# Attention on fp32r halves in two halves of TensorE's rows, sums through DRAM, output projection partly in the last unit

## The chip, the cores and the metric

One NeuronCore of a Trainium2 chip runs the whole program. The metric is the device time of one execution in microseconds, here the median of three runs.

## The reference

The program is a small transformer stack over 4 sequences of 1024 tokens with 128 features, in fp32. Six blocks follow each other, each behind a layer norm and with a residual: token mixing, attention, token mixing again, a mixture of eight experts with a shared one, a linear recurrence, the mixture again. The change lies in attention:

```python
q = (x @ w_q).reshape(B, S, 16, 8).transpose(0, 2, 1, 3)   # 16 heads of 8 features
k = (x @ w_k).reshape(B, S, 4, 8).transpose(0, 2, 1, 3)    # 4 key heads, each for 4 query heads
...
q, k = _apply_rope(q), _apply_rope(k)
scores = jnp.einsum('bhqd,bhkd->bhqk', q, k) * scale
attn = jax.nn.softmax(scores, axis=-1)
out = jnp.einsum('bhqk,bhkd->bhqd', attn, v)
return out.transpose(0, 2, 1, 3).reshape(B, S, D_MODEL) @ w_o
```

## The kernel before, in words

The stages of the program (`macaron_kernel`) run one after another, each a block in which every engine has its own instruction list and the order is written by hand; engines wait for one another by semaphores. Attention takes three stages.

`project_stage` (L427) normalizes and turns the tokens in 8 chunks of 512, forms queries, keys and values with fp32 matmuls and rotates them. The fp32 queries and keys are then split into three bf16 parts (`PARTS` = 3, L354): ScalarE rounds to the first part, VectorE takes the rest, ScalarE rounds again, GpSimd takes the last rest. The parts go to DRAM (`store_queries`, `store_keys`). So that all nine products of parts come from one matmul, `Units.load` (L395) reads them back with repetitions: 3 x 3 x 8 = 72 rows of queries and 72 of keys.

`attention_stage` (L601) works in 16 units: one sequence and one key head, so four query heads with 1024 queries and 1024 keys. A unit has two halves of 512 queries, a half has eight key tiles (kt) of 128 keys. Everything is done twice. Pass 1 (`pass1`, L716) has queries on the output partitions and all 1024 keys along them; VectorE takes the maximum over the keys (`take_maximum`, L816). The maxima of a half are transposed by PE, negated and split in two bf16 parts, and SP writes them as two further rows (`put_maxima`) into the queries of the second pass, which has 74 rows. Scores of pass 2 (`scores`, L740) have keys on partitions; ScalarE takes the exponential (L890), and `values` (L750) multiplies with the values and a column of ones, four heads in four column groups of 32, summing over the eight kt. VectorE copies the sums (L842), PE turns them (`turn_sums`, L761), VectorE divides by the sum of weights (L848, L851).

Pass 1 runs one unit ahead: the half of unit u holds, kt by kt, two scores, the values of the kt before, two more scores and two tiles of pass 1 of unit u + 1 (four matmuls). This order is the list of PE in `half_unit`:

```python
for kt in range(KT):
    ...
    scores(i, n, half, kt, 0)
    scores(i, n, half, kt, 1)
    ...
        values(i, n, half, kt - 1)
    ...
        scores(i, n, half, kt, 2)
        scores(i, n, half, kt, 3)
    if more:
        pass1(i, n + 1, half, 2 * kt)
        pass1(i, n + 1, half, 2 * kt + 1)
```

Scores have two banks of PSUM, in the last unit four, as pass 1's banks are free there. SP issues the loads of the next units and the maxima. `attention_out_stage` (L896) gathers eight chunks with ScalarE, turns them, multiplies by w_o and adds to x, then takes the statistics of the next norm (`chunk_sums`, L218). `recycle_stage` clears semaphores.

Of the kernel before, what the change touches and what calls it, by code (L numbers as in the profile page):

```python
# [125 lines left out]
def recycle_stage(k):  # L126


    nc = k.nc
    numbers = sorted(sem.num for sem in k.used)  # L130
    with nc.Block() as block:
        @block.sync
        def _(sp):
            sp.sem_clear(range(numbers[0], numbers[-1] + 1))
    assert numbers == list(range(numbers[0], numbers[-1] + 1)), numbers
    for sem in k.used:
        nc.release_semaphore(sem)
    k.used.clear()
# [215 lines left out]
PARTS = 3  # L354
SPLIT = PARTS * PARTS * HD
AUG = SPLIT + 2
VW = 32
# [18 lines left out]
class Units:  # L376

    LOADS = 2 * PARTS

    BUFFERS, QUAD = 4, 4  # L380

    def __init__(self, k, ctx, qd, kd):
        self.qd, self.kd = qd, kd
        self.q_parts = [k.sb(f"q_parts{c}", [P, PARTS, CH], BF16, ctx) for c in range(self.BUFFERS)]
        self.k_parts = k.sb("k_parts", [P, PARTS, CH], BF16, ctx)
# [3 lines left out]
        self.q1 = [k.sb(f"q1{j}", [SPLIT, 2, G, CH], BF16, ctx) for j in range(2)]  # L389
        self.k1 = [k.sb(f"k1{j}", [SPLIT, T], BF16, ctx) for j in range(2)]  # L390
        self.q2 = [k.sb(f"q2{j}", [AUG, 2, G, CH], BF16, ctx) for j in range(2)]
        self.k2 = [k.sb(f"k2{j}", [AUG, T], BF16, ctx) for j in range(2)]
        self.q1_in, self.q2_in = ([k.sem(f"{n}{j}") for j in range(2)] for n in ("q1_in", "q2_in"))

    def load(self, sp, q, kk, sem, u):  # L395

        unit_q, unit_k = self.qd[ds(u, 1), :, :, :, :, :], self.kd[ds(u, 1), :, :, :]
        for a in range(PARTS):
            rows = slice(a * HD * PARTS, (a + 1) * HD * PARTS)
            sp.dma_start(kk[rows, :], unit_k.rearrange("u d i t -> (u d i) t")).then_inc(sem, 16)  # L400

            sp.dma_start(q[rows, :, :, :], unit_q[:, :, a, :, :, :].rearrange("u d (b h) r t -> (u d) b (h r t)", b=1)
                         .to_broadcast([HD, PARTS, G * T])).then_inc(sem, 16)
# [16 lines left out]
    def load1(self, sp, u, j):  # L420
        self.load(sp, self.q1[j], self.k1[j], self.q1_in[j], u)

    def load2(self, sp, u, j):
        self.load(sp, self.q2[j], self.k2[j], self.q2_in[j], u)


def project_stage(k, w, units):  # L427
# [7 lines left out]
    s = {n: k.sem(n) for n in ("xn_ready turned xt_ready q_ready q_turned q_rotated q_split1 q_rest q_split2 q_split3 "  # L435
                               "k_ready k_turned k_rotated k_split1 k_rest k_split2 k_split3 v_ready v_copied v_filled "
# [1225 lines left out]
```

## Time and profile before

| | |
|---|---|
| median of 3 runs | 1635.24 us (1632.47 to 1635.45) |
| the profiled execution's own time | 1635.16 us |
| its span | 1633.4 us |
| busy: PE, VectorE, ScalarE, GpSimd | 1413.8, 1085.0, 893.8, 342.3 us |
| first and last copy of attention's sums | 185.9 and 901.3 us |
| maxima (L816), busy | 603.1 us |
| exponentials (L890), busy | 538.4 us |

PE is TensorE's matmuls and PEld its weight loads, DVE is VectorE, ACT is ScalarE, POOL is GpSimd, SP is the queue that issues the DMAs. Busy times are of the one profiled execution. A row of a group ends with the idle time of the engine just ahead of its instructions and with what ended it.

### The profile page before, as it was taken

What the parts mean: (1) busy time and instruction counts of PE and PEld (TensorE: products, weight loads), DVE (VectorE), ACT (ScalarE), POOL (GpSimd) and SP (SyncE); (2) the same over time, 40 slices, a digit from 0 to 9 for tenths busy, and PEclk for the clock granted to TensorE, in tenths of its full rate; (3) what the DMA queues carried; (4) which work ended last, traced back from release to release, by engine and by line L of the source; (5) the groups of instructions that cost most, each with busy time, mean ns of one, the idle gap of its engine ahead of it and who ended that gap; (6) DMA issues with size and microseconds to landing.
All of it is one profiled execution on the core that took longest, in us unless ns stands there. A gap on an engine that the chain in (4) does not pass through costs nothing. (4 is left out here: it accounts for less than half of the span.)

```text
span 1633.4 us, 28910 instructions
## 1 busy us (share of the span) xinstructions
PE 1413.8 (87%) x8120; PEld 759.1 (46%) x8121; DVE 1085.0 (66%) x1904; ACT 893.8 (55%) x1989; POOL 342.3 (21%) x343
## 2 busy tenths in 40 slices
PE   4778999999999999999999677949996587769991
PEld 3431333333333333333332465639995374469991
DVE  4879788888888888888883485415553765235552
ACT  5430677777777777777778653315453532135550
POOL 2240000000000000000000012754443205734444
PEclk9885999999999999999999786979998678979996
DMA  7623011111001111110100000122221201122215
GB/s 229 254 77 94 19 38 38 37 36 36 16 21 36 37 37 37 36 30 14 30 19 1 1 1 17 53 58 62 59 61 48 76 1 40 53 62 60 60 52 158
DMA packets 65985, 85.33 MB, mean 52 GB/s; under 512 B 13794, under 2 KB 54120, under 8 KB 63232
## 3 DMA queue, kind: packets, MB, share of 16 engines
q1 hardware_dynamic: 57216, 67.59, 14.2%
q0 software_dynamic: 8704, 16.93, 3.1%
q8 instruction: 34, 0.56, 0.1%
q14 instruction: 31, 0.25, 0.1%
HBM read 51.68 MB, written 33.57 MB: 52 GB/s over the span
## 5 line engine op out<-in xcount | busy, mean ns | idle before, releaser
L816 DVE TENSOR_REDUCE attend_maxima<-attend_s 128x1 f32<-128x1024 f32 x512 | 603.1, 1220 | 100.1 <-PE attend_s L724 99.1
L890 ACT ACTIVATE attend_weights<-attend_st 128x512 f32<-128x512 f32 x992 | 538.4, 594 | 227.7 <-PE attend_st L740 227.7
L740 PE MATMUL attend_st<-mix_q,mix_k 74*128 74x512 bf16 x992 | 309.8, 387 | 0.3 <-ACT attend_weights L890 0.3
L724 PE MATMUL attend_s<-mix_k,mix_q 72*128 72x512 bf16 x1024 | 281.5, 396 | 12.8 <-SPq L63 7.9
L750 PE MATMUL attend_pv<-attend_weights,attend_v 128*32 128x512 f32 x2048 | 274.5, 608 | 0.6 <-ACT attend_weights L890 0.6
L740 PEld LDWEIGHTS attend_st<-mix_q,mix_k 74*128 74x128 bf16 x992 | 77.5, 97 | 311.1 <-ACT attend_weights L890 280.2
L1362 POOL DMA_INDIRECT results<-moe_y,moe_index x144 | 141.5, 983 | 186.4 <-DVE moe_y L1178 180.2
L724 PEld LDWEIGHTS attend_s<-mix_k,mix_q 72*128 72x128 bf16 x1024 | 98.1, 99 | 154.6 <-DVE attend_maxima L816 31.7
L1161 DVE TENSOR_TENSOR moe_hidden<-moe_silu,moe_up 128x352 f32<-128x352 f32 x144 | 75.1, 521 | 124.8 <-ACT moe_silu L1329 117.0
L705 POOL COPY attend_v<-mix_values 128x256 f32 (+1 forms) x16 | 6.4, 400 | 699.7 <-PE attend_pv L750 697.4
L1329 ACT ACTIVATE moe_silu<-moe_gate 128x352 f32<-128x352 f32 x144 | 66.8, 464 | 149.9 <-PE moe_up L1262 149.9
L1285 PE MATMUL moe_down<-w_down,moe_ht 128*128 (+1 forms) x864 | 121.0, 276 | 0.1
L1285 PEld LDWEIGHTS moe_down<-w_down,moe_ht 128*128 128x128 f32 (+1 forms) x864 | 107.7, 191 | 1.4 <-issue 0.7
L1303 ACT ACTIVATE moe_sh_silu<-moe_gate 128x512 f32<-128x512 f32 (+1 forms) x48 | 28.4, 596 | 103.9 <-PE moe_up L1199 103.9
L1168 DVE TENSOR_TENSOR moe_xt_lower<-moe_turn,moe_xt_upper 128x128 fp32r<-128x128 f32 x144 | 42.0, 292 | 64.4 <-ACT moe_xt_upper L1341 58.1
L1354 POOL DMA_INDIRECT slots<-recur_moe_rows,recur_moe_slot x64 | 61.3, 958 | 98.3 <-DVE recur_moe_slot L1134 79.1
L1071 DVE TENSOR_TENSOR moe_sh_hidden<-moe_sh_silu,moe_up 128x512 f32<-128x512 f32 (+1 forms) x48 | 32.7, 685 | 70.3 <-ACT moe_sh_silu L1303 70.3
L1354 POOL DMA_INDIRECT slots<-mix_moe_rows,mix_moe_slot x64 | 63.5, 991 | 70.7 <-DVE mix_moe_slot L1134 51.5
L1279 PE MATMUL moe_turn<-ident,moe_rows 128*128 128x128 f32 x144 | 40.4, 280 | 43.2 <-DMA moe_rows<-slots 41.6
L1273 PE MATMUL moe_ht<-ident,moe_hidden 128*128 128x128 f32 (+1 forms) x432 | 71.5, 274 | 2.8 <-issue 2.0
L750 PEld LDWEIGHTS attend_pv<-attend_weights,attend_v 128*32 128x32 f32 x2048 | 40.4, 108 | 68.6 <-issue 67.1
L1341 ACT ACTIVATE moe_xt_upper<-moe_turn 128x128 fp32r<-128x128 f32 x144 | 40.4, 280 | 51.2 <-PE moe_turn L1279 51.2
(219 smaller groups left out, 1931.7 us busy)
## 6 DMA issues: line engine op xcount, KB each, us to landing
mix_q<-query_parts SPq DMA_DIRECT2D x96, 192.0 KB
slots<-filler SPq DMA_DIRECT2D x16, 585.0 KB, 15.9
moe_rows<-slots SPq DMA_DIRECT2D x144, 65.0 KB, 1.8
mix_k<-key_parts SPq DMA_DIRECT2D x96, 48.0 KB
recur_both<-results SPq DMA_DIRECT2D x4, 1024.0 KB, 9.6
output_both<-results SPq DMA_DIRECT2D x4, 1024.0 KB, 9.6
query_parts<-mix_q_parts SPq DMA_DIRECT2D x24, 128.0 KB, 2.3
results<-moe_y,moe_index POOLq DMA_INDIRECT x144
```

Source lines behind the costliest of these rows:

```text
L724: last = pe.matmul(s1_ps[m % 2][:, j * CH:(j + 1) * CH], q1[n % 2][:, half, r, t * P:(t + 1) * P], k1[n % 2][:, j * CH:(j + 1) * CH], star ...
L740: pe.matmul(bank, k2[n % 2][:, kt * P:(kt + 1) * P], q2[n % 2][:, half, r, :], start=True, stop=True).then_inc(s["st_full"], 1)
L750: last = pe.matmul(pv_ps[r * 32:(r + 1) * 32, :], v2[n % 2][:, kt, :], weights[kt % 2][:, r, :], start=(kt == 0), stop=(kt == KT - 1))
L816: dve.reduce_max(maxima[n % 2][:, half, m % G, m // G:m // G + 1], s1_ps[m % 2][:, :], AX.X)\
L890: act.activation(weights[kt % 2][:, r, :], score_bank(i, n, m * 4 + r)[0], ACT.Exp, scale=SCALE)\
L1161: dve.tensor_tensor(hidden[j % 2][:, :], silu[j % 2][:, :], up_ps[j % 2][:, 0:F], ALU.mult)\
L1168: dve.tensor_tensor(xt_lower[q][:, :], turn_ps[:, 0:P], xt_upper[q][:, :].bitcast(F32), ALU.subtract)\
L1273: last = pe.transpose(ex_ht_ps[0:width, h, :], hidden[(j - 1) % 2][:, first:first + width], k.ident[:, :])
L1285: last = pe.matmul(down_ps[j % 2][:, 0:D], ht[j % 2][0:width, h, :], w["down"][0:width, ds(e, 1), h, :].rearrange("p a f -> p (a f)"), sta ...
L1329: act.activation(silu[j % 2][:, :], gate_ps[j % 2][:, 0:F], ACT.Silu).then_inc(x["ex_silu_done"], 1)
L1354: pool.indirect_dma_start(slots[:, :], bass.IndirectOffsetOnAxis(m["slot"][c][:, n:n + 1], 0), m["rows"][c][:, n, :], None).then_inc(scatt ...
L1362: pool.indirect_dma_start(results[:, :], bass.IndirectOffsetOnAxis(index[j][:, :], 0), y[j][:, :], None, bounds_check=B * T * CHOICES - 1, ...
```

## The change

Queries and keys are split into two fp32r parts (`PARTS` = 2), so four products of parts take 4 x 8 = 32 rows, and with two rows for the maximum 34 (`AUG`). The operands lie twice in the buffers, on partitions 0 to 33 and 64 to 97 (`SIDE` = 64). In pass 1 the two matmuls of a tile take one half of the keys each, one on each side (`fill`); in pass 2 heads alternate between the sides (`place`, `head`). In a kt, scores and tiles of pass 1 are interleaved. Scores have three banks, in the last unit too. The rows for the maximum in the keys and pass 1's operands are loaded once, as constants, by SP.

The maxima are split before they are transposed (VectorE, at the head of a half) and copied by ScalarE; the transposed maxima share the bank of the values. ScalarE copies the sums, SP sends them to DRAM as features by tokens (`send`), and they are neither transposed nor divided there. In the last unit SP loads chunks 0 to 5 back, VectorE inverts the sums of weights, PE spreads the inverses over the features of a head by a matmul with a 0/1 table (`widen`), VectorE multiplies (`normalize`), PE projects (`project`), one such PE operation in each of 12 kt, and VectorE adds and takes the statistics. The output stage does the same for chunks 6 and 7. The split in the projection stage is one rounding (ScalarE) and one subtraction (GpSimd for queries, VectorE for keys). Temporary buffers of that stage lie in `k.attended`, and `recycle_stage` clears semaphores in runs of numbers.

```diff
-PARTS = 3
+PARTS = 2
 SPLIT = PARTS * PARTS * HD
 AUG = SPLIT + 2
+SIDE = 64
+PAIRS = G // 2
+ROWS = SIDE + AUG
...
-        self.q1 = [k.sb(f"q1{j}", [SPLIT, 2, G, CH], BF16, ctx) for j in range(2)]
-        self.k1 = [k.sb(f"k1{j}", [SPLIT, T], BF16, ctx) for j in range(2)]
...
+        self.q1 = [k.sb(f"q1{j}", [ROWS, 2, G, CH], F32R, ctx) for j in range(2)]
+        self.k1 = [k.sb(f"k1{j}", [ROWS, CH], F32R, ctx) for j in range(2)]
+        self.q2 = [k.sb(f"q2{j}", [ROWS, 2, G // PAIRS, CH], F32R, ctx) for j in range(2)]
+        self.k2 = [k.sb(f"k2{j}", [ROWS, T], F32R, ctx) for j in range(2)]
...
+    def load1(self, sp, u, j):
...
+        for side in range(2):
+            for a in range(PARTS):
+                rows = slice(side * SIDE + a * HD * PARTS, side * SIDE + (a + 1) * HD * PARTS)
+                sp.dma_start(self.k1[j][rows, :].bitcast(F32),
+                             unit_k[:, :, :, side * CH:(side + 1) * CH].rearrange("u d i t -> (u d i) t"))\
+                  .then_inc(self.q1_in[j], 16)
+                sp.dma_start(self.q1[j][rows, :, :, :].bitcast(F32),
...
+    def load2(self, sp, u, j):
...
+class Attended:
...
+    EARLY = CHUNKS - 2
...
+    def send(self, sp, o_sb, u, half, sent):
+        for g in range(G):
+            sp.dma_start(self.sums[ds(u, 1), g, :, half * CH:(half + 1) * CH].rearrange("u r t -> (u r) t"),
+                         o_sb[g * 32:g * 32 + HD + 1, :]).then_inc(sent, 16)
...
+    def invert(self, dve, tile, rows):
+        return dve.reciprocal(self.recip[tile][rows, :], self.dens[tile][rows, :])
+
+    def widen(self, pe, n, wide):
+        rows = slice(n % 4 * 32, n % 4 * 32 + H)
+        return pe.matmul(wide, self.spread[rows, :], self.recip[n // 4][rows, :], start=True, stop=True)
+
+    def normalize(self, dve, n, wide):
+        return dve.tensor_tensor(self.cols[n % 2], self.rows[:, n, :], wide, ALU.mult)
...
+        def place(r):
+
+            return slice(r % 2 * SIDE, r % 2 * SIDE + AUG), r // 2
...
+            def half_unit(i, n, half, before):
                 u = unit(i, n)
-                if exists(i, n + 2):
+                if half == 0 and not exists(i, n + 1):
+                    sp.wait_ge(s["dens_set"], nth(2))
+                    for j in range(2):
+                        sp.wait_ge(o_out[j], nth(SENT * HKV * attended.EARLY // 2))
+                    for c in range(attended.EARLY):
+                        attended.load(sp, c, rows_in)
+                if half == 1 and exists(i, n + 2):
 
                     sp.wait_ge(s["s1_full"], nth(u * 32 + 32))
                     units.load1(sp, u + 2, n % 2)
-                if exists(i, n + 1):
+                if half == 0 and exists(i, n + 1):
 
                     after(sp, s["pv_done"], u * 16)
                     units.load2(sp, u + 1, (n + 1) % 2)
...
+                if before:
+                    bn, bhalf = before
+                    sp.wait_ge(s["o_copied"], nth(unit(i, bn) * 2 + bhalf + 1))
+                    attended.send(sp, o_sb[bhalf], unit(i, bn), bhalf, o_out[bhalf])
+                if exists(*following(i, n, half)[:2]):
+                    put_maxima(*following(i, n, half))
...
+            def fill(n, half, m, into):
+
+                t, r = m // G, m % G
+                for side in range(2):
+                    rows = slice(side * SIDE, side * SIDE + AUG)
+                    last = pe.matmul(into[:, side * CH:(side + 1) * CH],
+                                     q1[n % 2][rows, half, head(r), t * P:(t + 1) * P],
+                                     k1[n % 2][rows, :], start=True, stop=True)
+                last.then_inc(s["s1_full"], 1)
...
+            def turn_maxima(i, n, half):
+
+                h = unit(i, n) * 2 + half
+                pe.wait_ge(s["m_split"], nth(h + 1))
+                after(pe, s["m_copied"], h)
+                after(pe, s["o_copied"], h - 1)
+                pe.transpose(maxima_ps, minus[:, :, :].rearrange("p a m -> p (a m)"), k.ident[:, :])\
+                  .then_inc(s["m_turned"], 1)
...
+                m = kt * 4 + r
+                rows, g = place(r)
+                back = (1, 0, 2)[m] if m < BANKS else BANKS - m - 1
+
+                after(pe, s["exp_done"], unit(i, n) * 64 + half * 32 - back)
+                pe.matmul(st_ps[m % BANKS][:, :], k2[n % 2][rows, kt * P:(kt + 1) * P],
+                          q2[n % 2][rows, half, g, :], start=True, stop=True).then_inc(s["st_full"], 1)
...
-                if kt == 0:
-
-                    after(pe, s["o_copied"], u * 2 + half)
+                if kt == 0 and exists(*following(i, n, half)[:2]):
+
+                    pe.wait_ge(s["m_copied"], nth(u * 2 + half + 2))
...
+            def between(i, n, half, kt, tile):
+
+                step = half * KT + kt
+                if exists(i, n + 1):
+                    pass1(i, n + 1, half, 2 * kt + tile)
+                elif tile == 1 and 1 <= step <= 2 * attended.EARLY:
+                    if step % 2:
+                        widen(step // 2)
+                    else:
+                        project(step // 2 - 1)
...
                     scores(i, n, half, kt, 0)
+                    between(i, n, half, kt, 0)
                     scores(i, n, half, kt, 1)
...
+                    scores(i, n, half, kt, 2)
+                    between(i, n, half, kt, 1)
+                    if kt == 1 and exists(*following(i, n, half)[:2]):
+                        turn_maxima(*following(i, n, half))
+                    scores(i, n, half, kt, 3)
                     if kt:
                         values(i, n, half, kt - 1)
                     elif before:
                         values(i, *before, KT - 1)
...
+            dve.wait_ge(rows_in, 16 * attended.LOADS * attended.EARLY)
+            attended.invert(dve, 0, slice(0, P)).then_inc(s["inverted"], 1)
+            attended.invert(dve, 1, slice(0, 64)).then_inc(s["inverted"], 1)
+            for c in range(attended.EARLY):
+                dve.wait_ge(s["wide_ready"], nth(c + 1))
+                after(dve, s["out_ready"], c - 1)
+                attended.normalize(dve, c, wide_ps[c % 2]).then_inc(s["cols_ready"], 1)
+                dve.wait_ge(s["out_ready"], nth(c + 1))
+                attended.add(k, dve, c, out_ps[c % 2]).then_inc(s["added"], 1)
+                chunk_sums(k, dve, s["added"], nth(c + 1), c)
...
+                        if kt == 1 and r == 0 and exists(*following(i, n, half)[:2]):
+                            copy_maxima(*following(i, n, half))
+                    if kt == 0 and before:
+                        copy_sums(i, *before)
```

## Rows read from the trace of the kernel before

**Rows 1.** The page's head: span, then busy us (share of the span) and instructions by engine.
```profile
span 1633.4 us, 28910 instructions
...
PE 1413.8 (87%) x8120; PEld 759.1 (46%) x8121; DVE 1085.0 (66%) x1904; ACT 893.8 (55%) x1989; POOL 342.3 (21%) x343
```

**Rows 2.** Windows: stretch, length, busy time (count) by engine, granted clock, DMA share, GB/s.
```profile
400.00:600.00 200.00, 200.00 (x1137) 63.28 (x1133) 172.13 (x179) 147.58 (x272) 1.60 (x4) 1.00 0.13 36
...
873.00:900.00 27.00, 26.60 (x169) 6.60 (x161) 1.80 (x5) 26.61 (x54) 0.00 (x0) 1.00 0.01 2
```

**Rows 3.** Group of the maxima, 150 to 860 us: count, busy us, mean ns, idle before and releaser.
```profile
L816 DVE TENSOR_REDUCE attend_maxima<-attend_s 128x1 f32<-128x1024 f32 x482 | 567.9, 1220 | 96.8 <-PE attend_s L724 95.8
```

**Rows 4.** Line L842 (ns min/median/max, first and last start), then single starts in the timeline.
```profile
L842 DVE COPY attend_o_sb<-attend_pv x32: 680/682/692, 185.9 to 901.3; 128x512 f32<-128x512 f32 x32
...
397.59 0.68 DVE L842 COPY attend_o_sb<-attend_pv 128x512 f32<-128x512 f32 x1
...
421.10 0.68 DVE L842 COPY attend_o_sb<-attend_pv 128x512 f32<-128x512 f32 x1
...
867.92 0.68 DVE L842 COPY attend_o_sb<-attend_pv 128x512 f32<-128x512 f32 x1
```

**Rows 5.** Timeline of one key tile: start us, length us, engine, line, operation.
```profile
406.22 0.61 PE L740 MATMUL attend_st<-mix_q,mix_k 74*128 74x512 bf16 x2
...
406.66 1.03 PE L724 MATMUL attend_s<-mix_k,mix_q 72*128 72x512 bf16 x4
407.30 2.36 DVE L816 TENSOR_REDUCE attend_maxima<-attend_s 128x1 f32<-128x1024 f32 x2 [0.59 <-PE attend_s L724]
...
407.53 0.65 PE L740 MATMUL attend_st<-mix_q,mix_k 74*128 74x512 bf16 x2
...
408.11 1.06 PE L750 MATMUL attend_pv<-attend_weights,attend_v 128*32 128x512 f32 x8
...
409.10 0.60 PE L740 MATMUL attend_st<-mix_q,mix_k 74*128 74x512 bf16 x2
```

**Rows 6.** Timeline of ScalarE in the last unit.
```profile
881.85 1.08 ACT L890 ACTIVATE attend_weights<-attend_st 128x512 f32<-128x512 f32 x2
...
882.82 1.09 ACT L890 ACTIVATE attend_weights<-attend_s 128x512 f32<-128x512 f32 x2
```

**Rows 7.** Timeline of the experts' fp32r matmuls of 352 columns, and one weight load.
```profile
1154.30 0.19 PEld L1258 LDWEIGHTS moe_up<-mix_upper_up,moe_xt_upper 128*128 128x128 f32 x1
...
1154.45 0.33 PE L1258 MATMUL moe_up<-mix_upper_up,moe_xt_upper 128*128 x1
...
1154.62 0.32 PE L1259 MATMUL moe_up<-w_up,moe_xt_upper 128*128 x1
```

**Rows 8.** Line L740 alone.
```profile
L740 PE MATMUL attend_st<-mix_q,mix_k x992: 377/381/634, 155.7 to 897.8; 74*128 74x512 bf16 x199
```

**Rows 9.** Windows of pass 1 of unit 0 and of the first half.
```profile
130.00:140.00 10.00, 8.86 (x18) 1.17 (x17) 10.00 (x9) 0.00 (x0) 0.00 (x0) 0.50 0.54 158
155.50:168.00 12.50, 12.24 (x36) 2.72 (x35) 6.37 (x6) 5.43 (x10) 0.00 (x0) 0.50 0.43 116
```

**Rows 10.** Timeline at the end of the projection stage.
```profile
118.02 1.89 PE L724 MATMUL attend_s<-mix_k,mix_q 72*128 72x512 bf16 x4 [7.95 <-SPq L63]
```

**Rows 11.** Matmuls (timeline), reciprocals and stores of maxima (lines), a DMA issue (page).
```profile
105.26 1.10 PE L554 MATMUL project_q<-project_xt,w_q 128*128 128x512 f32 x2
...
914.20 1.06 PE L938 MATMUL attended_out<-w_o,attended_cols 128*128 128x128 f32 x8
...
L114 DVE RECIPROCAL rstd<-root x9: 175/352/353, 14.8 to 1320.0; 128x32 f32<-128x32 f32 x5, 128x8 f32<-128x8 f32 x4
...
L664 SPq DMA_DIRECT2D mix_q<-attend_minus_m x64: 502/578/591, 147.9 to 874.9; - x64
...
query_parts<-mix_q_parts SPq DMA_DIRECT2D x24, 128.0 KB, 2.3
```

**Rows 12.** Timeline, last statistics of the output stage.
```profile
919.68 0.88 DVE L218 BATCH_NORM_STATS2 stats<-x 128x6 f32<-128x128 f32 x4
```

More of the change, by code:

```diff
@@ L129, in recycle_stage @@
     nc = k.nc
-    numbers = sorted(sem.num for sem in k.used)
+    runs = []
+    for number in sorted(sem.num for sem in k.used):
+        if runs and number == runs[-1][-1] + 1:
+            runs[-1].append(number)
+        else:
+            runs.append([number])
     with nc.Block() as block:
@@ L133, in _ @@
         def _(sp):
-            sp.sem_clear(range(numbers[0], numbers[-1] + 1))
-    assert numbers == list(range(numbers[0], numbers[-1] + 1)), numbers
+            for run in runs:
+                sp.sem_clear(range(run[0], run[-1] + 1))
     for sem in k.used:
@@ L715, in _ @@
         def _(pe):
-            def pass1(i, n, half, m):
-                step = half * 16 + m
-                if not (isinstance(i, int) and unit(i, n) == 0 and step < 2):
-                    after(pe, s["s1_max"], unit(i, n) * 32 + step - 1)
-                t, r = m // G, m % G
-                for j in range(2):
-                    last = pe.matmul(s1_ps[m % 2][:, j * CH:(j + 1) * CH], q1[n % 2][:, half, r, t * P:(t + 1) * P],
-                                     k1[n % 2][:, j * CH:(j + 1) * CH], start=True, stop=True)
-                last.then_inc(s["s1_full"], 1)
@@ L728, in turn_maxima @@
-            def turn_maxima(i, n, half, scaled):
-                pe.wait_ge(s["s1_max"], nth(unit(i, n) * 32 + (half + 1) * 16))
-                after(pe, s["o_scaled"], scaled)
-                pe.transpose(small_flat[0:G * HT, 0:P], maxima[n % 2][:, half, :, :].rearrange("p g t -> p (g t)"),
-                             k.ident[:, :]).then_inc(s["m_turned"], 1)
-            def scores(i, n, half, kt, r):
-                m = half * 32 + kt * 4 + r
-                bank, ahead = score_bank(i, n, m)
-                after(pe, s["exp_done"], unit(i, n) * 64 + m + 1 - ahead)
-                pe.matmul(bank, k2[n % 2][:, kt * P:(kt + 1) * P],
-                          q2[n % 2][:, half, r, :], start=True, stop=True).then_inc(s["st_full"], 1)
+            def fill(n, half, m, into):
+                t, r = m // G, m % G
+                for side in range(2):
+                    rows = slice(side * SIDE, side * SIDE + AUG)
[3 more added lines that the diff above has]
+                last.then_inc(s["s1_full"], 1)
@@ L751, in values, with widen @@
                                      start=(kt == 0), stop=(kt == KT - 1))
                 last.then_inc(s["pv_done"], 1)
-            def turn_sums(halves):
-                pe.wait_ge(s["o_copied"], nth(halves))
-                pe.wait_ge(s["m_split"], nth(halves + 1 if not isinstance(halves, int) else min(halves + 1, 2 * U)))
-                after(pe, s["o_scaled"], halves - 1)
-                for t in range(HT):
-                    last = pe.transpose(small_flat[:, t * P:(t + 1) * P], o_sb[:, t * P:(t + 1) * P], k.ident[:, :])
-                last.then_inc(s["o_turned"], 1)
+            def widen(c):
+                if c == 0:
+                    pe.wait_ge(spread_in, 16)
+                pe.wait_ge(s["inverted"], nth(c // 4 + 1))
+                after(pe, s["cols_ready"], c - 1)
+                attended.widen(pe, c, wide_ps[c % 2]).then_inc(s["wide_ready"], 1)
@@ L942, in _ @@
         @block.vector
         def _(dve):
-            for n in range(CHUNKS):
-                tiles = chunk_tiles(n)
+            dve.wait_ge(rows_in, 16 * attended.LOADS * len(last_chunks))
+            attended.invert(dve, 1, slice(64, P)).then_inc(s["inverted"], 1)
+            for n, c in enumerate(last_chunks):
+                dve.wait_ge(s["wide_ready"], n + 1)
+                attended.normalize(dve, c, wide_ps[c % 2][:, :]).then_inc(s["cols_ready"], 1)
+            for n, c in enumerate(last_chunks):
```

383 lines of the change are left out of this document (185 added, 198 removed).

## The prediction

> **What bounds the kernel now.** I read the page first: PE is busy 87% of the span, VectorE 66%, ScalarE 55% [rows 1]. That is an average over stages, so next the windows: between 400 and 600 us, inside attention, PE is busy 200.00 of 200 us at a granted clock of 1.00, VectorE 172 and ScalarE 148 [rows 2]. PE is the bound there, and all that is changed lies in or beside this stage. The reader is to see that no other engine is full, but that VectorE is not far behind.
>
> The groups of instructions give VectorE's floor: a maximum over 128x1024 takes 1.18 us of its time (567.9 us over 482; each lasts 1220 ns, the next starts inside it) [rows 3]. Where ScalarE is never kept waiting, in the last unit, two exponentials take 882.82 - 881.85 = 0.97 us of its time, four 1.94; two together last 1.08, so one lasts 0.60 from start to end [rows 6].
>
> The rhythm is read from the copies of the sums, one per half unit: 32 of them, the steady ones 421.10 - 397.59 = 23.51 us apart, and from the first at 185.9 us to 867.92 us there are 29 such steps: 682.0 / 29 = 23.52 us [rows 4]. Then come two shorter halves, 33.4 us to the last copy at 901.3.
>
> One key tile (kt) of such a half is a loop on PE, from 406.22 to 409.10: 2.88 us [rows 5]. Two scores begin at 406.22, four matmuls of pass 1 at 406.66, two scores at 407.53, values (eight instructions, four column groups of fp32) at 408.11, next scores at 409.10. So a 512-column matmul costs (407.53 - 406.66) / 4 = 0.218 us, eight of them 1.74, the values 0.99, and some 0.15 us is waits around them. VectorE's two maxima start at 407.30 and last 2.36 of the 2.88 us. Eight times 2.88 is 23.0; the remaining 0.5 us of a half is PE's transposes of sums and maxima.
>
> **What the change does to one key tile.** Eight matmuls of 72 or 74 bf16 rows become eight of 34 fp32r rows, on rows 0-33 or 64-97 of the array. If two neighbours on different halves run together, the order (side 0 or 1) S0, F0 F1, S1 S2, F0 F1, S3 is five slots and not eight.
>
> The time of one fp32r matmul: the experts' matmuls of 352 columns start 0.17 us apart (1154.45, 1154.62; three more such steps follow) [rows 7]; 352 columns at the rate of the bf16 ones would be 0.150 us, so fp32r adds 0.01 to 0.02 and 512 columns cost about 0.23 us. So five slots are 1.15 us. With values at 0.99 and 0.15 of switching, PE needs 2.29 us against 2.88. That is below VectorE's 2.36, so the bound moves.
>
> Whether halves of rows overlap no row shows. The nearest rows are the column groups: the values' eight instructions of 512 columns, fp32 in several passes each, take 0.99 us together [rows 5], less than the eight bf16 matmuls that stand one behind the other (1.74). Full overlap gives 1.15 us for the scores and pass 1, none gives 8 x 0.23 = 1.84, more than now. I take the overlap, as independent parts of the array do overlap in those rows, and keep both ends.
>
> What is late next? Two candidates. VectorE: 2 x 1.178 = 2.36 us per kt. The other is a loop through ScalarE and PE: three banks of scores, so S3 waits for the exponential of S0, and behind it stand the values and the next S. In rows: an exponential 0.60 [rows 6], S3 0.23, values 0.99 [rows 5], from the start of a matmul to its end 0.38 [rows 8], about 0.06 each for two signals: 2.32 us. Exposed weight loads are the unknown: 0.19 us each in fp32r [rows 7], at nothing if they are prefetched, at up to 0.4 us for two exposed ones. The two loops share PE's order, so they will not mesh perfectly. I take 2.45 us per kt, ends 2.36 and 2.75.
>
> **Half unit.** Eight kt are 19.6 us. VectorE loses its copy of the sums, reciprocal, scaling and wide splits, gets two small splits ahead of the half (about 0.4 us at 0.2 each, an estimate from the 0.35 us of a 128x32 reciprocal, which is longer [rows 11]). ScalarE gets the copy of the sums (about 0.5 us as an exponential) and that of the maxima (0.3): 32 x 0.485 + 0.8 = 16.3 us a half, so it still has 3 us of room. But the copy of the sums, the transpose of the maxima and their copy stand in a row before the values of kt 0 in one shared bank; PE stands behind them, and I put 0.4 us of that on the path (nothing to 1.0). Half: 20.4 us, so 3.1 us less than 23.5. Over 29 steps: -90 us. With the ends of a kt (2.36 and 2.75) the half is 19.5 or 22.8, the sum -116 or -20.
>
> SP's queue: per unit it issued 12 loads, now 20, plus 8 sends and 8 stores of maxima, at about 0.6 us each [rows 11]: 22 us of 41. In a first half 12 loads and 4 sends stand ahead of the maxima (some 10 us), which have about 17 us; a landing takes 2.3 us [rows 11]. Covered, with 4 us left; nothing. The bytes per unit grow from 1.4 to 1.9 MB, and DMA is busy 0.13 there [rows 2].
>
> **Projection and start.** Each split is one conversion and one subtraction shorter, for keys at the end of the stage too; the first pass-1 matmul waited 7.95 us for SP (stage end) [rows 10]. Two operations of 0.7 us and the hops between go: -3 us (0 to -4; the load of queries, now of twice the element size, may take that place). The 12 loads of constant rows lie beside the projections. Pass 1 of unit 0 is paced by VectorE before and after: nothing. The first half of unit 0 runs mostly at the low clock (0.50 from 155.5 to 168) [rows 9] and is PE bound: five slots of 0.43 for eight, -3 us.
>
> **Last unit.** Before: 33.4 us for its halves [rows 4], paced by ScalarE at 1.94 to 1.97 per kt [rows 6]. After: no four banks of scores, and between S2 and S3 of 12 of the 16 kt an fp32 operation of PE: widening (two instructions of 128x512, 1.10 us with their tail, some 0.87 in a row) or projecting (eight, 1.06, some 0.87) [rows 11]. Per such kt: three slots of scores 0.69, operation 0.87, values 0.99, switching 0.3: 2.85 us. 12 x 2.85 + 4 x 2.3 = 43.4. Before them VectorE inverts two tiles of 128x512. Rows show 128x32 at 352 ns and 128x8 at 175 ns [rows 11]: 7.4 ns per element, so 3.7 us each, an estimate. PE waits behind `inverted` and `cols_ready`, about 2.7 us. So 46 against 33.4: +12 us (+8 to +17).
>
> A rule on this place, from the Trainium skill (TensorEngine Tiling, Overview, Key Properties): changing the tiling mode drains the array. The values leave 0.99 us for 0.86 of streaming, so the trace agrees with about 0.13 per leaving [rows 5]. By it 12 operations in full-array form would cost 24 such switches, 3 us, which is about what my 0.3 per kt has.
>
> **Output stage.** Before, the last copy starts at 901.3 and the last statistics end at 920.6: 19 us [rows 4, 12]. After, only two chunks, but in a chain: copy 0.6, four sends and landing 4.7, stage end 1, four loads and landing 4.7, reciprocal 3.7, widening 1.1, two normalizations 1.4, projection 0.4 more, two additions of 0.68 and statistics of 0.87 3.1: 21 us. +2 (0 to +5). So moving six chunks into the unit buys nothing here.
>
> **Sum.** -3 - 3 - 90 + 12 + 2 = -82 us. The profiled execution took 1635.16 us (span 1633.4 and 1.8 around it), the median is 1635.24: 1553 us.
>
> **Rivals.**
> A: the hand-off loop decides, kt 2.7. Two exposed weight loads of 0.19 [rows 7] in the loop of 2.32. For it: every score, pass-1 pair and the values wait on a signal of their own. Against: before, such loads are hidden in rows of 0.218. Half 22.3, -35 + 8 = 1608 us.
> B, the slow side: matmuls on the two halves of rows run one behind the other. PE then needs 1.84 + 0.99 + 0.15 to 0.25 = 3.0 to 3.1 us per kt, half about 24.2 with the transpose: +0.7 x 29 = +20, and +8 from the rest: 1663 us. It decides from a kt of 2.9 on (half above 23.2). For it: no row shows such overlap, and neighbours S0 and F0 share a side. Against: the column groups overlap.
> C: TensorE's clock falls to 1.2 GHz. In pass 1 of unit 0 PE is busy 8.86 of 10 us and its clock stays at 0.50 [rows 9]; the change makes small gaps and uses fewer rows in the steady part. At 0.50 a kt would cost 5 x 0.43 + 1.9 + 0.1 = 4.1 us, a half 33.5: throughout +290, 1930 us; for half of the time about 1780. Against: between 873 and 900 us PE works only as fast as ScalarE lets it, and the clock is 1.00 [rows 2]. The Trainium skill (TensorE: Matmul & The Clock Gate, A second HAM failure mode: psum-queue depth-cycling) tells of a kernel whose short gaps between groups made the clock go up and down; by that, C; the last unit's rows speak against it.
> D: it goes better: a kt at VectorE's 2.36, nothing exposed, 1525 us.
>
> **Chances.** Forecast 0.60 (own range 1530 to 1585), A 0.14, B 0.13, C 0.06, D 0.07. Range for 8 in 10: 1515 to 1625, which takes in D and A and leaves out B and C. Slower by more than 0.2% (what a measurement of this kernel can tell from no change) is B and C: 0.18; within 0.2% 0.02; faster 0.80.
>
> **What would show it.** Right: copies of the sums about 20.4 us apart; VectorE nearly without idle time before its maxima; starts of the two matmuls of a pass-1 tile close together; the last unit's two halves 46 us in place of 33. Pass-1 pairs 0.23 us apart would show B, a granted clock below 1.00 between 200 and 750 us C, VectorE and PE both idle in each kt A. The whole is wrong if the spacing of the copies is not below 23 us, or if the maxima reach the next half's scores late (PE waiting for a DMA at the start of a half).

## The result and the profile after

The changed kernel takes 1960.39 us (median of 4 runs, 1945.36 to 1972.82), the kernel before 1635.01 beside it: ratio 1.199, 95% interval 1.190 to 1.208. The forecast was 1553. Rival C came true, with its place and nearly its price (1930 us). Of the two reasons that I had given for it, small gaps and fewer rows, the runs bear out the second.

The head of the page of the kernel after:

```profile
span 1943.4 us, 29314 instructions
...
PE 1712.1 (88%) x7976; PEld 944.1 (49%) x7977; DVE 1057.3 (54%) x1809; ACT 883.2 (45%) x2003; POOL 339.5 (17%) x343
```

PE's share has hardly changed against [rows 1] (88% for 87%), while VectorE and ScalarE have lost share (54% for 66%, 45% for 55%): they wait for PE. Busy time alone doesn't tell why. The windows do; their columns are those of [rows 2], and the third from the end is the granted clock:

```profile
100.00:110.00 10.00, 9.53 (x35) 3.99 (x34) 3.98 (x7) 2.09 (x10) 5.45 (x5) 1.00 0.49 113
115.00:120.00 5.00, 3.16 (x10) 1.39 (x10) 3.89 (x4) 0.00 (x0) 0.00 (x0) 0.50 0.30 92
400.00:600.00 200.00, 200.00 (x778) 79.97 (x774) 114.92 (x109) 104.34 (x205) 1.20 (x3) 0.50 0.13 32
1160.00:1165.00 5.00, 5.00 (x19) 2.25 (x19) 0.47 (x1) 3.23 (x7) 0.00 (x0) 0.50 0.02 5
1165.00:1170.00 5.00, 5.00 (x19) 1.77 (x18) 1.64 (x6) 1.95 (x5) 0.00 (x0) 0.72 0.00 0
1170.00:1175.00 5.00, 5.00 (x32) 2.05 (x31) 2.18 (x6) 3.04 (x6) 0.00 (x0) 1.00 0.01 3
```

In the stretch of [rows 2] PE is busy 200.00 of 200 us, as before, but at a granted clock of 0.50 (1.2 GHz) where the kernel before had 1.00 (2.4 GHz). Before, the clock was 0.50 in the first half too [rows 9] and rose behind it. Here it is 1.00 among the projection's matmuls of 128 rows, 0.50 when pass 1 begins, and stays there until the last unit, where pass 1 is gone and the first projecting matmuls (128 rows) come in:

```profile
1163.74 2.07 PE L658 MATMUL attend_s<-w_o,mix_q_parts 128*128 128x128 f32 x8
```

One key tile in the timeline (start, length, engine, line), which answers to [rows 5]:

```profile
601.63 0.79 PE L833 MATMUL attend_st<-mix_q,mix_k 34*128 34x512 f32 x1
601.64 1.21 PE L808 MATMUL attend_s<-mix_k,mix_q 34*128 34x512 f32 x2
...
602.24 1.04 PE L833 MATMUL attend_st<-mix_q,mix_k 34*128 34x512 f32 x2
...
602.66 1.04 PE L808 MATMUL attend_s<-mix_k,mix_q 34*128 34x512 f32 x2
...
602.90 2.36 DVE L914 TENSOR_REDUCE attend_maxima<-attend_s 128x1 f32<-128x1024 f32 x2 [1.71 <-PE attend_s L808]
603.11 0.79 PE L833 MATMUL attend_st<-mix_q,mix_k 34*128 34x512 f32 x1
...
603.84 1.93 PE L845 MATMUL attend_pv<-attend_weights,attend_v 128*32 128x512 f32 x8
...
605.70 0.28 PEld L833 LDWEIGHTS attend_st<-mix_q,mix_k 34*128 34x128 f32 x1 [1.66 <-issue]
```

The tile is 605.70 - 601.63 = 4.07 us (C said 4.1). Its eight matmuls take 603.84 - 601.63 = 2.21 us. At this clock 512 columns are 0.43 (twice the 0.218 worked out from [rows 5]), so one behind the other they would be 3.4: the halves of the rows do overlap, in about five slots, and B is out. A second row says so at the same clock on both sides, the first two tiles of pass 1, which answers to [rows 10]:

```profile
115.28 1.22 PE L808 MATMUL attend_s<-mix_k,mix_q 34*128 34x512 f32 x4 [5.75 <-DMA mix_q<-query_halves]
```

Four matmuls last 1.22 us where four lasted 1.89, the tail of the last one included in both. The copies of the sums, which answer to [rows 4]:

```profile
188.24 0.60 ACT L959 ACTIVATE attend_o_sb<-attend_pv 128x512 f32<-128x512 f32 x1 [1.38 <-PE attend_pv L845]
...
1156.66 0.60 ACT L959 ACTIVATE attend_o_sb<-attend_pv 128x512 f32<-128x512 f32 x1 [1.30 <-PE attend_pv L845]
...
1208.83 0.60 ACT L959 ACTIVATE attend_o_sb<-attend_pv 128x512 f32<-128x512 f32 x1 [1.19 <-PE attend_pv L845]
```

29 steps take 968.4 us, 33.39 each, against 682.0 and 23.52. That is +286.4. The start gives +2.3 (188.24 for 185.9), the last unit +18.8 (52.2 for 33.4), the output stage +1.1 (its last statistics end at 1229.15); the sum, 308.6, is the difference of the spans (310.0) within 1.4.

### The profile page after: what moved, and what is told of

It reads as the page before. It is cut to its first block and busy times, and to the rows that moved or that the text cites. A ratio compares the mean times of both kernels' runs of the same rounds, so it can differ in the third digit from the quotient of the medians.

```text
span 1943.4 us, 29314 instructions
## 1 busy us (share of the span) xinstructions
PE 1712.1 (88%) x7976; PEld 944.1 (49%) x7977; DVE 1057.3 (54%) x1809; ACT 883.2 (45%) x2003; POOL 339.5 (17%) x343
## 5 line engine op out<-in xcount | busy, mean ns | idle before, releaser
L833 PE MATMUL attend_st<-mix_q,mix_k 34*128 34x512 f32 x1024 | 572.0, 697 | 1.9 <-ACT attend_weights L979 1.9
L808 PE MATMUL attend_s<-mix_k,mix_q 34*128 34x512 f32 x1024 | 519.9, 675 | 16.5 <-DVE attend_maxima L914 10.7
L833 PEld LDWEIGHTS attend_st<-mix_q,mix_k 34*128 34x128 f32 x1024 | 276.9, 302 | 477.5 <-issue 357.4
L845 PE MATMUL attend_pv<-attend_weights,attend_v 128*32 128x512 f32 x2048 | 482.8, 1036 | 0.0
L808 PEld LDWEIGHTS attend_s<-mix_k,mix_q 34*128 34x128 f32 x1024 | 283.4, 316 | 56.1 <-DVE attend_maxima L914 28.2
L845 PEld LDWEIGHTS attend_pv<-attend_weights,attend_v 128*32 128x32 f32 x2048 | 50.7, 138 | 109.9 <-ACT attend_weights L979 94.2
```

The source lines that it names most:

```text
L808: last = pe.matmul(into[:, side * CH:(side + 1) * CH], q1[n % 2][rows, half, head(r), t * P:(t + 1) * P], k1[n % 2][rows, :], start=True, ...
L833: pe.matmul(st_ps[m % BANKS][:, :], k2[n % 2][rows, kt * P:(kt + 1) * P], q2[n % 2][rows, half, g, :], start=True, stop=True).then_inc(s[" ...
L845: last = pe.matmul(pv_ps[head(r) * 32:(head(r) + 1) * 32, :], v2[n % 2][:, kt, :], weights[kt % 2][:, r, :], start=(kt == 0), stop=(kt == ...
```

## The experiments

What has to be told apart is why the clock is low: short gaps or few rows that a matmul addresses (the two reasons in C), the state in which attention is entered, or the fp32r type. Behind that stands what the change is worth at the full clock. A time without a range is that of one execution.

**pad64: 64 rows on each side.** The contraction is filled up with constants that add nothing to the product (ones in the queries, zeros in the keys). Nothing in the order of the work changes.

```diff
+FULL = 64
-ROWS = SIDE + AUG
+ROWS = SIDE + FULL
...
-                    rows = slice(side * SIDE, side * SIDE + AUG)
+                    rows = slice(side * SIDE, side * SIDE + FULL)
...
-            return slice(r % 2 * SIDE, r % 2 * SIDE + AUG), r // 2
+            return slice(r % 2 * SIDE, r % 2 * SIDE + FULL), r // 2
```

> The changed kernel, but each scores and pass-1 matmul contracts over 64 rows of its side and not over 34: rows 34 to 63 are constants (queries 1, keys 0), loaded once, so results and the number and length of the matmuls stay. Theory R (the clock depends on how many of the array's rows the matmuls use): granted clock 1.00 in the steady part, a key tile about 2.66 us as the changed kernel shows with scores and values alone at 1.00, 1560 to 1640 us. Rival T (fp32r matmuls, or two at once, are what does not count): clock stays 0.50, key tile 4.07 us, about 1960 us. Rival E (the stage is entered at 0.50 and cannot climb): about 1960 us too.

Measured: 1575.82 us, against 1635.59 of the kernel before. Timed again:

> The changed kernel with its contractions filled up to 64 rows on each side, again, for an interval. The one look gave 1575.82 us against 1635.59, with the clock at 1.00 through attention. Expected of both theories (rows addressed decide the clock, and then the change is a gain): 1576 +- 3 us, ratio 0.962 to 0.966. A ratio of 0.98 or more would say that the look was a lucky one and the clock is not held in every execution.

Measured: 1576.94 us (1575.71 to 1579.81), ratio 0.9648, 0.9629 to 0.9667. A window of this run:

```profile
400.00:600.00 200.00, 199.42 (x1223) 77.48 (x1222) 181.57 (x172) 163.27 (x323) 2.00 (x5) 1.00 0.20 51
```

The same instructions on 64 instead of 34 rows, and the clock is at 1.00. Thirty idle rows on a side are worth 1960 - 1577 = 383 us, and the change, so mended, is 58 us faster than the kernel before. PE has a little more idle time here than in the kernel after (0.58 us of the 200 for none), so gaps are not what lowered its clock.

**pad_zero: the added rows hold zeros in queries too.**

> pad64 with the constant rows zero on both sides of the product (queries 0 too, not 1). If it is the addressed rows that count: granted clock 1.00 in the steady part, 1576 us. If the values that pass through the rows count: clock 0.50, about 1960 us.

Measured: 1576.48 us, clock 1.00:

```profile
400.00:600.00 200.00, 199.41 (x1225) 77.89 (x1225) 181.23 (x173) 163.03 (x322) 2.00 (x5) 1.00 0.20 50
```

What counts is that the rows are addressed, not what they hold.

**warm: full-array matmuls ahead of the first half.** PE waits for the first maxima and then gets 14 fp32 matmuls of 128 rows and 512 columns; the matmuls behind them are those of the kernel after, with 34 rows.

```diff
+            pe.wait_ge(s["m_copied"], nth(1))
+            for _ in range(14):
+                pe.matmul(pv_ps[:, :], k.ident[:, :], k.x[:, 0:TC, :].rearrange("p t d -> p (t d)"), start=True, stop=True)
             run(pe, half_unit)
```

> The changed kernel with 14 fp32 matmuls of 128 rows and 512 columns on PE between pass 1 of unit 0 and its first half (results are overwritten). Theory E (once at 1.00 the steady part holds it): clock 1.00 until the end of the stage, 1560 to 1640 us plus about 12 for the burst. Theory R and rival T: the clock rises in the burst and falls back to 0.50 soon after, about 1960 us plus about 10.

Measured: 1957.38 us. Windows of warm:

```profile
150.00:160.00 10.00, 9.66 (x19) 4.18 (x20) 3.57 (x5) 0.00 (x0) 0.00 (x0) 0.71 0.11 33
160.00:170.00 10.00, 9.96 (x31) 4.17 (x30) 3.29 (x3) 2.56 (x5) 0.00 (x0) 0.97 0.00 0
170.00:180.00 10.00, 10.00 (x42) 3.73 (x41) 5.78 (x6) 5.85 (x12) 0.00 (x0) 0.50 0.28 61
```

The added matmuls begin at 151.74 and end at 165.93. The clock is 1.00 for the next 2 us and 0.50 from 170 us on, within the first half and with PE busy 3.96 of the 4 us between. So the low clock is not a leftover of how attention is entered: this mix of matmuls did not hold the high one.

**bf16view: the same 34 rows in bf16.** Scores and pass 1 read the upper halves of the fp32r operands as bf16, so their lower bits are left out.

```diff
-                                     q1[n % 2][rows, half, head(r), t * P:(t + 1) * P],
-                                     k1[n % 2][rows, :], start=True, stop=True)
+                                     upper(q1[n % 2][rows, half, head(r), t * P:(t + 1) * P]),
+                                     upper(k1[n % 2][rows, :]), start=True, stop=True)
```

> The changed kernel, but scores and pass 1 read the upper 16 bits of each fp32r element as bf16 (a strided view), so the same 34 rows on the same two sides, of type bf16; the lower part of the split is cut to bf16 as well, so the scores are less exact. Rival T (type fp32r): clock 1.00, 1560 to 1640 us. Theory R: clock 0.50, key tile about 4.0 us, about 1950 us.

Measured: 1835.02 us, clock 0.50 in the same window:

```profile
400.00:600.00 200.00, 199.98 (x851) 38.85 (x852) 125.49 (x117) 113.30 (x224) 1.20 (x3) 0.50 0.16 39
```

The key tile is 3.69 us (4.0 expected), with 1.83 for its eight matmuls, and the half 30.4 for 33.4; weight loads take 38.85 us of the window where they took 79.97. So the type is not needed for the low clock, and it costs in another way.

The low clock lasts here from 120 to 1012 us, though, and not to the end. In the last two halves with pass 1 the same matmuls of 34 rows run at 1.00, as a window and the values of two neighbouring key tiles of bf16view show:

```profile
1014.00:1044.00 30.00, 29.37 (x198) 7.00 (x195) 28.62 (x28) 25.63 (x51) 0.00 (x0) 1.00 0.26 72
```

```profile
1017.25 1.07 PE L848 MATMUL attend_pv<-attend_weights,attend_v 128*32 128x512 f32 x8
...
1019.66 1.06 PE L848 MATMUL attend_pv<-attend_weights,attend_v 128*32 128x512 f32 x8
```

What raised the clock at 1012 us is open. So 34 rows do not forbid the high clock: they left it low for 890 us in this run, and to the last unit in the kernel after (from 120 us) and in warm (from 170 us), both fp32r. Whether bf16 makes such a rise likelier, one run cannot tell. The key tile at 1.00 is 1019.66 - 1017.25 = 2.41 us, which is what pad_bf16, further down, has on 64 rows: filling up costs no time by itself.

**before_fewrows: few rows in the kernel before.** Its order, its bf16 and its whole-array matmuls one behind the other stay; pass 1 contracts 34 of 72 rows, scores 10 of 74. Most products of the parts are left out, so this kernel does not give the program's result.

```diff
-                    last = pe.matmul(s1_ps[m % 2][:, j * CH:(j + 1) * CH], q1[n % 2][:, half, r, t * P:(t + 1) * P],
-                                     k1[n % 2][:, j * CH:(j + 1) * CH], start=True, stop=True)
+                    last = pe.matmul(s1_ps[m % 2][:, j * CH:(j + 1) * CH], q1[n % 2][0:34, half, r, t * P:(t + 1) * P],
+                                     k1[n % 2][0:34, j * CH:(j + 1) * CH], start=True, stop=True)
...
-                pe.matmul(bank, k2[n % 2][:, kt * P:(kt + 1) * P],
-                          q2[n % 2][:, half, r, :], start=True, stop=True).then_inc(s["st_full"], 1)
+                pe.matmul(bank, k2[n % 2][64:AUG, kt * P:(kt + 1) * P],
+                          q2[n % 2][64:AUG, half, r, :], start=True, stop=True).then_inc(s["st_full"], 1)
```

> The kernel before, but pass 1 contracts over 34 of its 72 rows and scores over 10 of 74 (the last ones, with the maxima), all bf16, one matmul behind the other as before; products of parts are left out of the scores. A matmul takes as long as before. Theory R: clock 0.50 in the steady part, a key tile 8 x 0.43 + 1.9 = 5.3 us, a half about 43 us, 2200 us. Rival T (type or overlap): clock 1.00, 1635 us.

Measured: 2336.8 us. A window and a key tile of before_fewrows:

```profile
400.00:600.00 200.00, 200.00 (x577) 33.80 (x579) 88.66 (x90) 75.59 (x140) 0.80 (x2) 0.50 0.05 15
```

```profile
700.45 1.88 PE L724 MATMUL attend_s<-mix_k,mix_q 34*128 34x512 bf16 x4
702.26 1.03 PE L740 MATMUL attend_st<-mix_q,mix_k 10*128 10x512 bf16 x2
703.22 1.94 PE L750 MATMUL attend_pv<-attend_weights,attend_v 128*32 128x512 f32 x8
705.09 1.03 PE L740 MATMUL attend_st<-mix_q,mix_k 10*128 10x512 bf16 x2
```

Four matmuls of pass 1 take 1.81 us, two scores 0.96, the values 1.87, where [rows 5] has 0.87, 0.44 to 0.58 and 0.99; with its second pair of scores the tile is 5.6 us for 2.88 (5.3 expected, hence 2337 and not 2200 us). The kernel before has a clock of 1.00 from 180 us to the last copy of the sums. Its rows alone bring it to 0.50, from 120 to 1602 us: no fp32r, no halves of rows, no new order. (34 rows in pass 1 and 10 in scores are changed together here.) This and pad64 show the cause from both sides: adding rows raises the clock of the one kernel, taking them away lowers that of the other.

**pad_swap: values ahead of the fourth score.** From here on all is built on pad64, to find what sets its key tile of 2.61 us (I had forecast 2.45). One in the timeline of pad64:

```profile
500.43 1.07 PE L850 MATMUL attend_pv<-attend_weights,attend_v 128*32 128x512 f32 x8
...
501.42 0.50 PE L838 MATMUL attend_st<-mix_q,mix_k 64*128 64x512 f32 x1
...
501.96 1.58 ACT L984 ACTIVATE attend_weights<-attend_st 128x512 f32<-128x512 f32 x3 [0.54 <-PE attend_st L838]
...
502.61 0.18 PEld L838 LDWEIGHTS attend_st<-mix_q,mix_k 64*128 64x128 f32 x1 [0.42 <-ACT attend_weights L984]
...
503.03 0.16 PEld L850 LDWEIGHTS attend_pv<-attend_weights,attend_v 128*32 128x32 f32 x8 [0.25 <-ACT attend_weights L984]
```

Values to score 0 0.99, to the first exponential 0.54, to score 3 (which needs that exponential's bank) 0.65, to the values 0.42: 2.60 in a ring.

```diff
-                    scores(i, n, half, kt, 3)
                     if kt:
                         values(i, n, half, kt - 1)
                     elif before:
                         values(i, *before, KT - 1)
+                    scores(i, n, half, kt, 3)
```

> pad64 (contraction over 64 rows a side), and in each key tile the values come before the fourth score. Theory H (the hand-off loop exponential of S0, S3, values, next S0, next exponential sets pad64's 2.61 us per key tile): the loop no longer has both S3's wait and the values in it, VectorE's 2.36 us becomes the floor: key tile about 2.4, half about 19.7 in place of 21.1 us, about 1.4 x 29 = 41 us less, 1535 us. Rival F (2.61 is PE's own work, exposed fp32r weight loads included): half stays at 21 us, 1575 us. Rival X (ScalarE waits longer for the fourth score): a key tile up to 2.9, 1640 us.

Measured: 1666.73 us (1660.08 to 1669.69), ratio 1.0184, 1.0159 to 1.0209; the key tile is 2.84. H's and F's times are both out, and X's 2.9 and 1640 us come nearest. The ring is not opened but moved, as the timeline of pad_swap shows:

```profile
503.07 2.06 ACT L984 ACTIVATE attend_weights<-attend_st 128x512 f32<-128x512 f32 x4 [0.78 <-PE attend_st L838]
...
503.72 0.50 PE L838 MATMUL attend_st<-mix_q,mix_k 64*128 64x512 f32 x1 [0.22 <-ACT attend_weights L984]
...
504.38 1.06 PE L850 MATMUL attend_pv<-attend_weights,attend_v 128*32 128x512 f32 x8
```

Now score 2 waits for an exponential that itself waited for the score behind the values. Two windows of pad_swap, one of the steady part and one of the last unit:

```profile
400.00:600.00 200.00, 179.26 (x1100) 63.87 (x1101) 166.85 (x153) 147.21 (x288) 1.61 (x4) 1.00 0.19 47
...
885.00:925.00 40.00, 36.72 (x135) 14.48 (x134) 9.01 (x24) 15.99 (x31) 0.00 (x0) 0.64 0.01 2
```

In the steady part PE is idle a tenth of the time and the clock stays at 1.00. In the last unit it goes up and down, on 64 rows too, and this unit takes 68.7 us for 47.7 in pad64: 21 of the 90 us by which pad_swap is behind pad64. Why it falls there was not tested.

**pad_ahead: score 0 of the next tile ahead of the values.**

```diff
-                    scores(i, n, half, kt, 0)
+                    if kt == 0:
+                        scores(i, n, half, kt, 0)
...
                     scores(i, n, half, kt, 3)
+                    if kt + 1 < KT:
+                        scores(i, n, half, kt + 1, 0)
```

> The filled-up kernel with score 0 of the next key tile issued between score 3 and the values, where it stood behind the values. Theory L (a loop of hand-offs sets the key tile of 2.61 us: exponential 0 -> score 3 -> values -> score 0 -> exponential 0): the old loop is opened, but a longer-lived wait takes its place: score 0 of the next tile waits for exponential 1 (0.49 after exponential 0), the values stand behind it, and exponential 0 of the next tile writes the weights that these values' end releases: 1.14 + 0.25 to 0.42 + 1.07 + 0.06 = 2.52 to 2.69 us per key tile, 1557 to 1596 us, and the first exponential of a tile is released by the values (their line) and no more by a score. Theory M (my first one, which sees only banks: nothing stands between the engines, VectorE's floor of 2.36 and PE's own work decide): 2.45 us, half 20.2, 1550 us. Theory P (PE's own exposed work, not the hand-offs, fills the 2.61): no change, 1576 us, PE without idle time in a key tile.

Measured: 1634.54 us (1632.06 to 1639.79), ratio 0.9996, 0.9986 to 1.0006; the key tile is 2.84 again. The timeline of pad_ahead:

```profile
499.99 1.06 PE L850 MATMUL attend_pv<-attend_weights,attend_v 128*32 128x512 f32 x8
...
501.20 2.12 ACT L987 ACTIVATE attend_weights<-attend_st 128x512 f32<-128x512 f32 x4 [0.72 <-PE attend_pv L850]
...
501.85 0.18 PEld L838 LDWEIGHTS attend_st<-mix_q,mix_k 64*128 64x128 f32 x1 [0.34 <-ACT attend_weights L987]
...
502.40 0.18 PEld L838 LDWEIGHTS attend_st<-mix_q,mix_k 64*128 64x128 f32 x1 [0.37 <-ACT attend_weights L987]
...
502.83 0.16 PEld L850 LDWEIGHTS attend_pv<-attend_weights,attend_v 128*32 128x32 f32 x8 [0.25 <-ACT attend_weights L987]
```

The exponential is now released by the values, whose buffer of weights it overwrites: 1.21 from their start, then 0.65, 0.55 and 0.43: 2.84. Theory L has the mechanism, but its three terms of 1.14, 0.25 to 0.42 and 1.13 came out at 1.20, 0.43 and 1.21, so its 2.52 to 2.69 missed; M and P fall (P because PE is busy 194 of 200 us and still slower than in pad64). Neither of the two orders helps with three banks and two buffers of weights. More buffers of weights were not tried.

**pad_bf16: pad64 with operands read as bf16**, lower bits left out.

> pad64 with scores and pass 1 reading the upper 16 bits of each element as bf16 (the lower part of the split is cut, scores less exact). It measures what fp32r costs in the steady part at 1.00: weight loads of 0.10 us and not 0.19, scores that end 0.38 us after their start and not 0.50. Theory H: some 0.2 to 0.3 us off the loop of 2.61, a half of 19.3 to 19.7 us, 1530 us. If fp32r costs nothing on the path: 1575 us.

Measured: 1539.08 us. A window and the values of two neighbouring key tiles of pad_bf16:

```profile
400.00:600.00 200.00, 196.46 (x1296) 47.05 (x1299) 191.10 (x181) 173.15 (x343) 2.01 (x5) 1.00 0.22 54
```

```profile
502.51 1.07 PE L853 MATMUL attend_pv<-attend_weights,attend_v 128*32 128x512 f32 x8
...
504.92 0.64 PE L853 MATMUL attend_pv<-attend_weights,attend_v 128*32 128x512 f32 x4
```

The key tile is 2.41. In pad64 a score's weight load is 0.18 and the matmul lasts 0.50; in bf16 0.09 and 0.40. The ring holds two such scores, so the type costs 0.20 us per tile. Eight tiles save 1.6 us, the half saves 1.2 of it (20.0 for 21.1), and the program 37 us. With that gone VectorE's floor of 2.36 [rows 3] is next.

**pad_early0: all eight chunks in the output stage**, none in the last unit. The output stage's loops over two chunks are written for eight, and it inverts all sums of weights.

```diff
-    EARLY = CHUNKS - 2
+    EARLY = 0
...
-            attended.invert(dve, 1, slice(64, P)).then_inc(s["inverted"], 1)
+            attended.invert(dve, 0, slice(0, P)).then_inc(s["inverted"], 1)
+            attended.invert(dve, 1, slice(0, P)).then_inc(s["inverted"], 1)
```

> pad64 with all eight chunks of the output projection in the output stage and none in the last unit. If the six chunks pay where they are: last unit's halves fall from 47.7 to about 43 us (16 x 2.66), the output stage grows by one more and a longer reciprocal (3.4 us) and six chunks at 2.3 us, from 21 to about 38: 1587 us, 12 slower than pad64's 1575.8. If they buy nothing (as the prediction had it): within 3 us of pad64.

Measured: 1601.96 us (1601.63 to 1603.13), ratio to before 0.9804, 0.9788 to 0.982, so 25 us more than pad64. Windows from the last copy but two to the last, and from there to the end of the output stage, of pad64 and then of pad_early0:

```profile
792.70:840.40 47.70, 45.77 (x249) 17.29 (x249) 17.27 (x38) 33.37 (x63) 0.00 (x0) 1.00 0.02 4
840.40:861.00 20.60, 5.85 (x20) 3.98 (x20) 7.78 (x14) 1.88 (x2) 0.00 (x0) 0.59 0.12 32
```

```profile
792.00:833.00 41.00, 33.51 (x189) 9.73 (x189) 0.00 (x0) 32.15 (x63) 0.00 (x0) 1.00 0.02 5
833.00:887.00 54.00, 29.90 (x80) 17.67 (x80) 24.80 (x53) 1.88 (x2) 0.00 (x0) 0.56 0.15 46
```

I had expected 12 us, with 38 for the output stage; it takes 53.4. Six chunks with their reciprocals cost 6.7 us inside the unit (47.7 - 41.0) and 33 outside it, where PE also works at a mean clock of 0.56: inside they fill PE's waits and run at the full clock.

## Why the prediction was wrong, step by step

| step | forecast | after, clock 0.50 | pad64, clock 1.00 |
|---|---|---|---|
| key tile | 2.45 us | 4.07 | 2.61 |
| half unit | 20.4 | 33.4 | 21.1 |
| start and first half | -6 | +2.3 | -6.3 |
| 29 steps | -90 | +286.4 | -68.9 |
| last unit | +12 | +18.8 | +14.3 |
| output stage | +2 | +1.1 | +1.3 |
| sum | -82 | +308.6 | -59.6 |

The two columns on the right are read as in the first section; for pad64 the copies start at 179.57, 792.70 and 840.41, its output stage ends at 860.95.

**The clock** is the step that failed, and it alone made a gain a loss. The key tile was summed at 1.00, from "five slots", 0.99 for values and 0.15. I held C at 0.06 for two reasons, gaps and fewer rows, and judged both by one row, the last unit's 1.00 [rows 2]. That row has gaps but 74-row scores: it speaks against the gaps and says nothing of the rows. So the fewer rows were named and then put at a small chance by a row that does not bear on them. The prices of C were good: 4.07 for 4.1, 33.4 for 33.5, 1960 for 1930.

Short gaps, the other reason given with C, do not explain the kernel after: PE is busy 200.00 of 200 us in its window, where pad64 (199.42) and pad_swap (179.26) have more idle time and a clock of 1.00. The Trainium skill (TensorE: Matmul & The Clock Gate, A second HAM failure mode: psum-queue depth-cycling), which I had put beside C, tells of a clock that goes up and down between groups of matmuls; here it stays down (0.50 from 120 to 1160 us), in a stretch without gaps. By that rule C came out with the right sign, but its condition is not met in this stretch. A clock that goes up and down, with PE waiting between groups, is seen in attention in one place only, the last unit of pad_swap (0.64 in the window above).

**The overlap of the row halves** was right: 2.21 us for eight matmuls at 0.50, about five slots. B, which would have cost 28 us at the full clock, is excluded.

**The key tile at 1.00** is 2.61, between forecast and A (2.7). The ring of hand-offs was in the prediction with 2.32 us. Its terms "S3 0.23" and "nothing if they are prefetched" were too small: from an exponential's start to score 3 it is 0.65 (0.60 forecast with 0.06), but from score 3 to the values 0.42, and from score 0 to the exponential 0.54, both with a weight load of 0.18 exposed. pad_bf16 shows that this is fp32r's part: 2.41 without it. So A's cause was right and its price 0.1 high. Of the half of 21.1, 8 x 2.61 = 20.9 leaves 0.3 for splits, transpose and copies, where I had 0.8.

**Start and first half**: pass 1 begins at 115.28 for 118.02, -2.7 for -3. The first half's -3 was worked out at 0.50 throughout, but the kernel before had left the low clock by 170 us. From the start of pass 1 to the first copy it took 67.9 us, the kernel after 73.0, and pad64, which also rises by 170 us, 64.0.

**Last unit**: 47.7 us at the full clock for 46. The reciprocal of 128x512 is 3.3 us, not 3.7. Three banks of scores there cost more than thought: without any of the twelve operations (pad_early0) the unit still takes 41.0 against 33.4 before. The same ring stands there with three banks: in pad_early0 the values of three neighbouring key tiles start at 812.21, 814.91 and 817.57. The 3 us for switches of the tiling mode, put beside the forecast's 0.3 per key tile, rest on 0.86 us of streaming that no row shows, and no run here tests such a drain (the Trainium skill has it in TensorEngine Tiling, Tiling Modes, Key Properties, and not under Overview as cited).

**Output stage**: +1.3 for +2. But the sentence that moving six chunks into the unit "buys nothing here" was wrong: it buys 25 us. I had set two chunks after against eight before, whose chain needed no reciprocals, no widening and no way through DRAM; the thing to compare was eight chunks of the new kind.

## What to carry to other kernels

When a change makes contractions shorter, ask how many rows each matmul addresses, and look at the granted clock of the stretch before any duration: packing 34 rows on two sides saved three of PE's eight slots in a key tile and went with half of its clock for nearly all of attention. Filling each side up to 64 rows with zeros costs no slot, and here it turned 1.20 of the time before into 0.965. Where two engines hand over through few buffers, write the ring down link by link with the exposed weight load in it; moving one instruction in it moves the wait (2.61, 2.84, 2.84), and a shorter link shortened it (2.41 in bf16).

## What the hardware showed that I had not expected

- TensorE stayed at 1.2 GHz with PE busy 200.00 of 200 us, on matmuls of 34 rows on two sides in fp32r and of 34 and 10 rows one behind the other in bf16, beside values that have all 128 rows. With 64 rows a side, zeros or not, it was at 2.4 GHz through the steady part of every run. How many rows would do, whether pass 1 or scores weigh more, and whether the rows of each matmul count or those of the two that run together, the runs don't tell.
- The rule is not strict on either side: bf16view ran at 2.4 GHz on 34 rows from 1014 to 1044 us, and pad_swap's last unit, on 64 rows, had a mean of 0.64.
- The clock rose in the last unit, where matmuls of 128 rows come in among the 34-row ones and pass 1 is gone (0.50, 0.72, 1.00 in three stretches of 5 us). In before_fewrows, where pass 1 ends and no projecting matmuls come in, it stays at 0.50 to the end of the unit; its scores have 10 rows, though, so this only hints at the 128-row matmuls.
- Matmuls on rows 0 to 33 and 64 to 97 overlap in fp32r (at 0.50, four of them 1.22 us for 1.89 one behind the other) and in bf16 (at 0.50, a key tile's eight 1.83 us in bf16view).
- An fp32r weight load of 128 columns takes 0.18 to 0.19 us for 0.09 to 0.10 in bf16 at the full clock, 0.28 at the low one; in pad64's ring it is exposed twice, which makes the link from score 3 to the values 0.42 us for 0.32 in bf16.
- VectorE's reciprocal of 512 fp32 columns takes 3.3 us, five times its multiplication of the same size (0.69).
